# Where and when a Perceiver kernel loads and splits the weights of its experts, and how self attention's maxima are negated

**Profiler page.** The page is one execution under the profiler, slowest core; times in us unless marked ns, Lnnn a source line. Parts: engine busy times, 40 slices in busy tenths (PEclk is TensorE's granted clock), DMA queues, the critical chain, the costliest instruction groups (busy, mean ns, idle before and its releaser), DMA issues. The chain is left out here.

```text
span 603.4 us, 16420 instructions; the slowest of 8 cores (601.6 to 603.4 us)
## 1 busy us (share of the span) xinstructions
PE 555.5 (92%) x6606; PEld 428.1 (71%) x6606; DVE 484.3 (80%) x717; ACT 396.0 (66%) x809; POOL 191.4 (32%) x238
## 2 busy tenths in 40 slices
PE   0479999999999999999999999999999999888786
PEld 0355689569857975896689668857975798565684
DVE  6998878888887987797879787887987774686886
ACT  0686676568667856785677568666866764374774
POOL 5103720461066007402730371056007500150222
PEclk9979999999999999999999999999999999968999
DMA  8934631452155116403541362145005400692000
GB/s 192 267 20 92 141 84 29 104 129 60 32 117 125 47 41 153 125 6 72 136 109 28 79 147 66 28 110 127 6 10 132 98 2 1 204 293 81 2 2 10
DMA packets 48491, 52.87 MB, mean 88 GB/s; under 512 B 7584, under 2 KB 35616, under 8 KB 47904
## 3 DMA queue, kind: packets, MB, share of 16 engines
q1 hardware_dynamic: 48416, 51.83, 35.2%
HBM read 23.36 MB, written 0.13 MB: 39 GB/s over the span
## 5 line engine op out<-in xcount | busy, mean ns | idle before, releaser
L663 DVE TENSOR_TENSOR PL<-PR 128x1024 f16<-128x1024 f32 x136 | 166.4, 1228 | 39.5 <-ACT PR L497 38.6
L650 DVE TENSOR_REDUCE maxes<-psS 128x2 f32<-128x1024 f32 x128 | 150.8, 1219 | 31.6 <-PE psS L809 31.6
L497 ACT ACTIVATE PR<-psS 128x1024 f32<-128x1024 f32 x136 | 139.7, 1027 | 45.8 <-PE psS L821 45.7
L380 POOL TENSOR_TENSOR K_lo<-Kf,K_hi 128x512 f16<-128x512 f32 x56 | 64.6, 1154 | 249.5 <-ACT Kf L463 226.7
L387 POOL TENSOR_TENSOR VP<-Vf,VP 128x256 f16<-128x256 f32 x136 | 92.3, 679 | 44.5 <-ACT VP L490 30.8
L832 PE MATMUL psK<-VP,PR 128*128 128x129 f16 x1088 | 84.6, 220 | 0.2 <-ACT PR L497 0.2
L821 PE MATMUL psS<-QA,KS 128*128 128x256 f16 x544 | 81.9, 273 | 0.9
L821 PE MATMUL psS<-QB,KU 65*128 65x256 f16 x544 | 80.6, 272 | 0.0
L832 PEld LDWEIGHTS psK<-VP,PR 128*128 128x128 bf16 x1088 | 71.5, 98 | 6.4 <-ACT PR L497 1.9
L724 PE MATMUL psV<-Wqkv_hi,XT_hi 128*128 128x128 f16 x544 | 75.0, 219 | 0.7
L724 PE MATMUL psV<-Wqkv_hi,XT_lo 128*128 128x128 f16 x544 | 74.8, 219 | 0.0
(11 more groups left out here) (269 smaller groups left out, 865.5 us busy)
## 6 DMA issues: line engine op xcount, KB each, us to landing
W_late<-in_experts SPq DMA_DIRECT2D x11, 768.0 KB, 12.8
KS<-K_hi SPq DMA_DIRECT2D x64, 128.0 KB, 2.3
KS<-K_lo SPq DMA_DIRECT2D x64, 128.0 KB, 2.4
KU<-K_hi SPq DMA_DIRECT2D x64, 128.0 KB, 2.4
W_early<-in_experts SPq DMA_DIRECT2D x6, 768.0 KB, 5.9
W_early<-in_ctx SPq DMA_DIRECT2D x4, 1024.0 KB, 11.6
Wqkv_raw<-in_L_xattn_Wkv SPq DMA_DIRECT2D x16, 128.0 KB, 3.4
Wqkv_raw<-in_L_xattn_Wq SPq DMA_DIRECT2D x8, 128.0 KB, 2.5
```

The lines of the kernel that those rows point to most:

```text
L380: nc.gpsimd.tensor_tensor(K_lo[:, slot, cols], Kf[:, u % 2, 0:unit_width(u)], K_hi[:, slot, cols], ALU.subtract).then_inc(k_lo2, 1)
L497: nc.scalar.activation(PR[:, buf, :], psS[:, buf, :], ACT.Exp, scale=S_SCALE).then_inc(probs, 1)
L650: nc.vector.tensor_reduce(maxes[:, u, 2 * i:2 * i + 2], guesses[:, 2 * i:2 * i + 2, :], AX.X, ALU.max).then_inc(guess_read, 1)
L663: nc.vector.tensor_tensor(PL[:, buf, :], PR[:, buf, :], hi, ALU.subtract).then_inc(rest, 1)
```

**Starting point.**

- median of 3 runs: 605.38 us
- profiled execution: 605.09 us, span of the slowest core 603.4 us
- TensorE, VectorE, ScalarE, GpSimd busy: 92%, 80%, 66%, 32%
- last pair's steps: 478.5 to 506 us
- self attention: 514 to 550.5 us
- mixture: 550.7 to 601 us

**Computes.**

```python
x = x + cross_attention(ctx_1024, layernorm(x))  # 4 x 256 latents on 4096 + 256 keys, 16 heads of 64
x = x + self_attention(layernorm(x))             # 16 heads of 16, circulant projections
x = x + mixture(layernorm(x))                    # 16 routed experts, best 4 per token, and one shared

g = zeros(T, 16); g[t, sel] = softmax(logits[t, sel])      # sel: top 4 of logits + bias
out = shared(x) + sum(g[:, e:e+1] * ((silu(x @ w1[e].T) * (x @ w3[e].T)) @ w2[e].T) for e in range(16))
```

**Modification.** The arrays XT_hi and XT_lo lie in a new tile `W_mid` of six experts' size, into which experts 6 to 11 are loaded once the last value projection is done. Experts 6 and 7 are split in six pieces each in the last pair's steps, expert 8 and three pieces of 9 between these steps and self attention, the fourth piece of 9 and expert 10 in self attention, two pieces of 11 in its tail, and 22 pieces (two of 11 and experts 12 to 16) in the mixture. `W_late` holds experts 12 to 16. In self attention the factor -A_SCALE on the maxima goes: the reduction writes them negated, and the scale is put into the mask that multiplies the queries. Eight products that keep TensorE busy are added to its steps.

```diff
+LAST_STEPS = (4, 5, 6, 7, 8, 9, 11, 12, 13, 14, 15, 16)
+OUTPUT_PIECES = ((8, 0), (8, 1), (8, 2), (8, 3), (9, 0), (9, 1), (9, 2))
...
-        XT_hi = sb("XT_hi", [P, DC, NTOK], F16)
-        XT_lo = sb("XT_lo", [P, DC, NTOK], F16)
+        XT = experts.mid[:, :, :, :, :].rearrange("p x w c n -> p (x w c n)").bitcast(F16)
+        XT_hi, XT_lo = (XT[:, i * DC * NTOK:(i + 1) * DC * NTOK].rearrange("p (c n) -> p c n", c=DC) for i in range(2))
...
+            sp.wait_ge(v_proj, PAIRS * NS)
+            for x in range(experts.EARLY, experts.EARLY + experts.MID):
+                experts.load_one(sp, ins, x)
...
+                        if p == PAIRS - 1 and s in LAST_STEPS:
+                            experts.high(nc, act, experts.EARLY + LAST_STEPS.index(s) // 6, LAST_STEPS.index(s) % 6)
...
             nc.scalar.activation(spare[:, 3:4], ident[:, 0:1], ACT.Sqrt)
+            for x, i in OUTPUT_PIECES:
+                experts.high(nc, act, x, i)
             output_step(PAIRS - 1)
...
+                        if p == PAIRS - 1 and s - 1 in LAST_STEPS:
+                            experts.low(nc, dve, experts.EARLY + LAST_STEPS.index(s - 1) // 6, LAST_STEPS.index(s - 1) % 6)
                     if p + 1 < PAIRS:
                         start_pair(p + 1)
+                    else:
+                        experts.low(nc, dve, experts.EARLY + 1, 5)
...
             def output():
+                for x, i in OUTPUT_PIECES:
+                    experts.low(nc, dve, x, i)
...
             nc.scalar.activation(a_spare[:, 0:1], ident[:, 0:1], ACT.Exp)
+            experts.high(nc, act, 9, 3)
             for c in range(DC):
                 act.wait_ge(turned, c + 1)
                 nc.scalar.copy(YT[:, c, :], psH[:, c, 0:NLAT]).then_inc(turned_copied, 1)
+            for i in range(2):
+                experts.high(nc, act, 10, i)
...
-                                                bias=nmx[:, g, i:i + 1], scale=A_SCALE,
+                                                bias=nmx[:, g, i:i + 1],
...
+            nc.vector.tensor_scalar(side_mask[:, :], side_mask[:, :], A_SCALE, None, ALU.mult).then_inc(side_ready, 1)
+            dve.wait_ge(side_ready, 2)
+            experts.low(nc, dve, 9, 3)
+            for i in range(2):
+                experts.low(nc, dve, 10, i)
...
-                nc.vector.tensor_reduce(mx[:, g, :], psS[:, g % SBUFS, :].rearrange("p (i n) -> p i n", i=2), AX.X,
-                                        ALU.max).then_inc(mx_ready, 1)
-                dve.wait_ge(mx_ready, g + 1)
-                nc.vector.tensor_scalar(nmx[:, g, :], mx[:, g, :], -A_SCALE, None, ALU.mult).then_inc(nmx_ready, 1)
+                nc.vector.tensor_reduce(nmx[:, g, :], psS[:, g % SBUFS, :].rearrange("p (i n) -> p i n", i=2), AX.X,
+                                        ALU.max, negate=True).then_inc(nmx_ready, 1)
...
+                if 0 < g < PV_LAG:
+                    keep_busy(nc, psO[:, :], experts.first, BUSY_STEP)      # BUSY_STEP = 2
...
-        return 6 if x < self.EARLY else 4
+        return 6 if x < self.EARLY + 2 else 4
...
-LATE_PIECES = (0, 0, 3, 3, 3, 3, 3, 3, 3, 3, 3, 3, 3, 3, 4)
+LATE_PIECES = (0, 0, 2, 2, 1, 2, 2, 1, 2, 2, 2, 2, 2, 2)
```

More of the change, by code:

```diff
@@ L945 @@
 BUSY_GROUP = 5
+BUSY_STEP = 2
 BUSY_NORM, BUSY_TURNED, BUSY_SUMS, BUSY_MERGED, BUSY_NORM2, BUSY_TURNED2 = 16, 2, 6, 3, 14, 2
@@ L1025, in self_attention @@
         QM = [sb(f"QM_{part}", [P, DC, SIDES, OWN], F16) for part in ("hi", "lo")]
-        mx = sb("mx", [P, STEPS, 2])
         nmx = sb("nmx", [P, STEPS, 2])
@@ L1059, in self_attention @@
         scores = sem("scores")
-        mx_ready = sem("mx_ready")
         nmx_ready = sem("nmx_ready")
@@ L1146, in _ @@
                     copy_step(g - TURN_LAG)
-                if g >= STEPS:
-                    experts.high(nc, act, experts.EARLY, g - STEPS)
+                if STEPS <= g < STEPS + 2:
+                    experts.high(nc, act, 10, 2 + g - STEPS)
             nc.scalar.activation(a_spare[:, 0:1], ident[:, 0:1], ACT.Sqrt)
@@ L1152, in _ @@
             nc.scalar.copy(MT[:, :, :], psH[:, 0, 0:DC * OWN].rearrange("p (c n) -> p c n", c=DC)).then_inc(o_copied, 1)
-            experts.high(nc, act, experts.EARLY, TURN_LAG)
-            experts.high(nc, act, experts.EARLY + 1, 0)
+            for i in range(2):
+                experts.high(nc, act, 11, i)
         @block.vector
@@ L1209, in _ @@
                     copy_step(g - TURN_LAG)
+                if g > STEPS:
+                    experts.low(nc, dve, 10, 1 + g - STEPS)
             dve.wait_ge(probs, STEPS)
@@ L1222, in _ @@
                                     ALU.add).then_inc(o_ready, 1)
-            for i in range(experts.pieces(experts.EARLY)):
-                experts.low(nc, dve, experts.EARLY, i)
+            for i in range(2):
+                experts.low(nc, dve, 11, i)
             dve.wait_ge(xb_ready, 1)
@@ L1330 @@
     EARLY = 6
-    LATE = EX - EARLY
+    MID = 6
+    LATE = EX - EARLY - MID
     WN = 3 * DC * D
@@ L1337, in __init__ @@
         self.first = ctx.enter_context(nc.sbuf_tensor("W_first", [P, 2 * self.WN], F16))
+        self.mid = ctx.enter_context(nc.sbuf_tensor("W_mid", [P, self.MID, 3, DC, D], F32))
         self.late = None
@@ L1349, in pieces, with place @@
     def pieces(self, x):
-        return 6 if x < self.EARLY else 4
+        return 6 if x < self.EARLY + 2 else 4
     def pieces_before(self, x):
         return sum(self.pieces(y) for y in range(x))
+    def place(self, x):
+        if x < self.EARLY:
+            return self.early[:, x]
+        return self.mid[:, x - self.EARLY] if x < self.EARLY + self.MID else self.late[:, x - self.EARLY - self.MID]
     def raw(self, x):
-        t = self.early[:, x] if x < self.EARLY else self.late[:, x - self.EARLY]
+        t = self.place(x)
         return t.rearrange("p w c n -> p (w c n)")
@@ L1388, in load_one @@
     def load_one(self, sp, ins, x):
-        t = self.early[:, x] if x < self.EARLY else self.late[:, x - self.EARLY]
-        sp.dma_start(t, ins["experts"][x].rearrange("w (c p) n -> p w c n", p=P)).then_inc(self.loaded[x], 16)
+        sp.dma_start(self.place(x), ins["experts"][x].rearrange("w (c p) n -> p w c n", p=P)).then_inc(self.loaded[x], 16)
     def load_small(self, sp, ins):
@@ L1396, in load_late @@
     def load_late(self, sp, ins):
-        for x in range(self.EARLY, EX):
+        for x in range(self.EARLY + self.MID, EX):
             self.load_one(sp, ins, x)
-LATE_PIECES = (0, 0, 3, 3, 3, 3, 3, 3, 3, 3, 3, 3, 3, 3, 4)
+LATE_PIECES = (0, 0, 2, 2, 1, 2, 2, 1, 2, 2, 2, 2, 2, 2)
 def mixture(nc, ins, xs, out, ident, experts):
@@ L1467, in mixture @@
         Y_DOWN = 1.0 / (HID_UP * W_UP)
-        first_late = [(experts.EARLY + 1, i) for i in range(experts.pieces(experts.EARLY + 1))]
-        LATE = first_late + [(x, i) for x in range(experts.EARLY + 2, EX) for i in range(experts.pieces(x))]
+        LATE = [(11, 2), (11, 3)] + [(x, i) for x in range(12, EX) for i in range(experts.pieces(x))]
         TURN_OF = [sum(LATE_PIECES[:x]) for x in range(len(LATE_PIECES) + 1)]
@@ L1535, in _ @@
                 for y, i in late_of(x):
-                    if (y, i) != (experts.EARLY + 1, 0):
-                        experts.high(nc, act, y, i)
+                    experts.high(nc, act, y, i)
             high_step(EX - 1)
```

**Predicted.** The prediction took VectorE to pace the mixture and its negation to weigh on self attention's steps, with TensorE and ScalarE as next bounds: 605.4 - 4.5 - 3.5 + 0.8 = 598.2 us, range 594.2 to 601.8.

**Outcome.** Run time went down by 1.2%.

The changed kernel takes 597.35 us (median of 4 runs, 596.47 to 598.90) against 605.43 us: ratio 0.9875, 95% interval 0.9863 to 0.9887. The profiled execution took 597.58 us, with a span of 595.9 us on the slowest core. In some executions of any of these kernels one die runs longer at a lower clock; the medians given here count such a run, the ratios and their intervals leave it out.

What follows compares the result with a forecast made beforehand.

Steps and rivals of the forecast that it cites:

- The mixture's term: Mixture: with fewer splitting pieces VectorE drops to about 1.9 us per expert and TensorE sets the pace; 4.5 us off.
- an expert time of 2.25 us: Mixture: TensorE's hidden products (1.37 to 1.53 us) and down product (0.82) become each expert's pace, about 2.25 us with gaps.
- Self attention's term: Self attention's loop and tail: VectorE's 0.97 us negation goes from the 2.19 us step; 1 to 6 us gained, 3.5 taken.
- the 1.7 us forecast: Self attention: the step shrinks from 2.19 to about 1.7 us if the added busy products hold the clock; even chances.
- the next bound: Self attention: once the negation is gone, ScalarE, busy 1.6 us per step, is the next bound.
- The forecast that the step shrinks only if the busy products hold the clock: Self attention: only if the eight added busy products hold the granted clock, 0.59 before, does the step shrink; even chances.
- The first load's term: Last pair: the first load lands 5.9 us after issue, when the fifth step wants it; ScalarE waits, 0.8 us lost.
- The pieces in the last pair's steps: Last pair: VectorE's 0.35 us of idle time and the overlap of neighbours just hold the twelve pieces.
- The way to the other side, 607 us: Six queued loads land late and hold ScalarE; low clock eats self attention's gain, the mixture's chain the rest: 607 us.

**Why the prediction was right, and which of its terms were off.**

The prediction was 598.2 us in a range of 594.2 to 601.8; measured were 597.35 us, and 595.07 us when run again. The total was right partly because two misses offset each other.

**The main cause is the mixture**, where VectorE had set the pace with three splitting pieces per expert and TensorE sets it with two. With only the loads and splits moved, self attention as before, the kernel took 598.21 us in place of 605.02, and the mixture 43.6 us in place of 51.2. With one unused instruction of a piece's size put back on VectorE per expert, the mixture took 48.5 us, and an expert took 2.54 us, against 2.53 before the change and 2.00 after it.

**The mixture's term, 4.5 us: right mechanism, too small.** The term was taken from an expert time of 2.25 us, added up from groups of TensorE's products that stood alone: 1.37 us at the mixture's start, 1.53 and 0.82 us at its end (only the last two are in the rows that the prediction names). Such a group's time runs to the end of its last product; in a row of groups the next one starts before that. The kernel before already showed the spacing, where TensorE had two groups without a gap (core 2, starts of three neighbouring groups):

```profile
564.30 0.39 PE L1632 MATMUL f_psH<-Z_hi,W_early 128*128 128x128 f16 x4
565.64 0.60 PE L1644 MATMUL f_psY<-W_early,A_hi 128*128 128x256 f16 x4
566.30 0.39 PE L1632 MATMUL f_psH<-Z_hi,W_early 128*128 128x128 f16 x4
```

From start to start that is 1.34 and 0.66 us, 2.00 us for an expert, and the changed kernel runs at it. Measured to its own end, the down product that starts at 565.64 takes 0.82 us here too (its last two products run from 566.08 to 566.46), while the next group starts at 566.30. At clock 1.00 the gain is 51.17 - 43.62 = 7.55 us. On the slowest core of the first profile it was 5.85 us, since the granted clock there fell to 0.84 to 0.88 from 570 to 580 us and to 0.86 from 585 to 590, with TensorE busy all of the time.

**Self attention's term, 3.5 us of 1 to 6: right in size.** The slowest core gained 4.51 us in the first profile and 3.86 us when run again. The negation had set the step: with it put back and the busy products kept, the step took 2.20 us at clock 1.00. The step fell from 2.19 us to 1.74 where it has busy products, near the 1.7 us forecast, and to 1.49 where it has none; in the latter ScalarE, named as the next bound with 1.6 us, works without a gap. The forecast that the step shrinks only if the busy products hold the clock was right on six cores of eight: without them, and with the negation gone, two cores kept their clock all the same and took 30.85 us for self attention, less than the 32.4 us with them, and on the six where the clock fell it took 33.6 to 35.5 us, as TensorE at half clock then sets a step of about 2.55 us. With only the busy products added it was 36.2 to 37.3 us, against 35.5 to 36.9 before; with both, 32.4 us on most cores.

**The first load's term, 0.8 us of up to 1.5: right in kind, too small.** On the slowest core of the second measurement the first load took 7.6 us from its issue at 479.61 us, not 5.9. Across the traces of these loads ScalarE waited up to 2.37 us for it. Of such a wait 0.55 us was made up again; the rest lengthened the stretch of the last pair's steps and the output product, which was 35.84 us where the load was in time and up to 37.68 where it was not. On the slowest core of the first profile the stretch was 2.20 us longer: 1.25 us by this sum from its wait of 1.80 us, and the rest with a granted clock of 0.92 from 495 to 510 us. Two cores of its die that didn't wait for the load were longer by 0.94 and 1.19 us.

**The pieces in the last pair's steps: right that they are free.** That stretch is 35.84 us with them, where the load was in time, and 35.84 us without.

**The way to the other side, 607 us, did not come.** The six queued loads did land later, 11.2 us in the median, but only the first was waited for.

So in the first measurement the terms were each off by 1.0 to 1.4 us on the slowest core, more gain in the mixture and in self attention against a dearer last pair and 0.65 us ahead of it that had no term, and the sum was off by less than 1 us. In the second, without the fall of the clock on one die, the mixture gave 3 us more than forecast, and the time came near the lower end of the range.

**What to carry to other kernels.**

When the work of one engine that does not need to be in a stage is moved out of it, price what remains by the next engine's back-to-back spacing (start to start), not by the durations of groups that stand alone: the latter hid 3 us here, and the spacing could be read from the trace before the change. A wait and a low clock that bound the same step can each be worth little alone, as here; try them together. And the length of a wait isn't its cost: of each wait for the load 0.55 us was made up again here. Before closing a gap in a schedule, look for the buffer that it protects.

**What the runs showed of the hardware.**

**A two-column instruction on VectorE took as long as GpSimd's large one beside it.** Before, VectorE's negation of 128x2 took 0.17 us at 524.99 us, with GpSimd at rest, and 0.97 us in the steps. One such negation started at 534.10 us. The short one, and GpSimd's row beside the long one, in the kernel before:

```profile
524.99 0.17 DVE L1195 TENSOR_SCALAR nmx<-mx 128x2 f32<-128x2 f32 x1
...
534.01 1.04 POOL L1104 TENSOR_TENSOR a_PL<-PM 128x512 f16<-128x512 f32 x1 [1.16 <-ACT PM L1131]
```

GpSimd's instruction ends at 535.05 us, VectorE's at 535.07. The Trainium skill, page "SBUF — State Buffer", section "Who interferes with whom", says that GpSimd and some VectorE instructions, `tensor_scalar` among them, take the same port pair exclusively, and the one that starts later stands still until the other ends. The trace agrees: GpSimd started 0.09 us earlier. The reduction, which reads its operand from PSUM, took 0.67 us beside the negation before and 0.69 us now that it negates as well.

**The clock fell after two opposite kinds of stretch.** In self attention the granted clock went to 0.50, the level of 1.2 GHz, after stretches in which TensorE was busy 3.75 to 3.95 of 5 us (before) or 4.21 of 5 us (with the negation gone and no busy products). At the same 4.21 us it fell on core 1 and held on core 0, and core 0 then kept 1.00 from 535 to 545 us with 3.35 and 3.44 of 5 us busy, so the busy time alone doesn't tell on which core it falls. In the first profile of the changed kernel the clock fell on one die, to 0.81 to 0.92 over stretches of 5 us from 570 to 580, while TensorE was busy 5.00 of 5 us. On "TensorE: Matmul & The Clock Gate", in "Part 1: The HAM clock gate", the Trainium skill describes a limit on peak current that takes a whole die to 13/16 of the clock (0.81) once three of its cores run dense matrix products. That all four cores of one die shared the dip, with 0.81 to 0.84 from 575 to 580 us, is in keeping with it; that the same mixture ran at clock 0.99 or 1.00 on all cores of five other profiled executions is not, and no run here tells what brings it on.
